# FP4 feed-forward layers worked tile by tile, and low bits of queries and keys issued in another order

## The diff under test

In the FP4 stages x is normalised for both halves first, and the two halves are quantised in alternating operations; ScalarE makes the clamped magnitude from which the rounding constant comes, in place of two VectorE operations with integer bits. Gate, up, silu, the product h, its quantisation, the transposes and the down product go tile by tile, each tile with its own PSUM banks. VectorE rounds every tile of h; GpSimd does only the last multiplication by the scale, for all tiles but the last of a stage, which VectorE does. The residual of stage 3 is added in three parts, and the row statistics of stage 4's normalisation follow it ahead of the barrier. The filler products are placed between the tiles. In stage 1 the low bits of k for n = 1 are made ahead of the sine product of q. In stage 4 the low bits of a group of q are one operation over 128 partitions, not two over 32, with a column of constants that is zero where the high bits stay, and two of the four masks of the first group are made after score steps 0 and 2.

```diff
 
+    def put(self, ins):
+
+        ins.then_inc(self.sem, 1)
+        self.n += 1
+        return self.n
+
+    def till(self, value):
+
+        self.e.wait_ge(self.sem, value)
+
 
 def build(nc, a, out):
     ctx = ExitStack()
...
-        WARM_LN, WARM_COPY, WARM_TOP8, WARM_QUANT, WARM_H, WARM_STEP = 3, 4, 5, (22, 14), (28, 10), 3
+        WARM_LN, WARM_COPY, WARM_TOP8, WARM_QUANT, WARM_H, WARM_STEP = 3, 4, 5, (22, 14), (7, 14, 13), 3
...
-            return buf[:, 1, k * I4 + cols.start:k * I4 + cols.stop]
+        NB4 = I4 // BLK
+
+
+        GATE_BANK, UP_BANK, DOWN_BANK = (2, 3, 0, 1), (4, 5, 6, 7), ((2, 2, 3, 0), (6, 7))
...
+            return k < FT[r] - 1
+
+        def pool_tiles(r, k):
+
+            return (FT[0] - 1) * r + k + 1
 
         def fp4_pe(e, r):
-            nt = UT[r]
-
-            def gate_up(p):
-
+            nt = FT[r] // 2
+
+            def x_t(p):
                 n = 2 * r + p
                 e.wait_ge(s_qx, n + 1)
                 at(e, s_fxT, n)
                 for k in range(nt):
                     last = e.transpose(PS[:, 0, k * P:(k + 1) * P], xn[:, nt * p + k, :], ident[:, :])
                 last.then_inc(s_fxt, 1)
-                if p == 0:
-                    keep_warm(e, 6, WARM_COPY - 1)
-                e.wait_ge(s_fxT, n + 1)
...
+                    last = e.matmul(PS[:, bank, cols:cols + D], f_hT[:, k // 2, k % 2, c, :], wd[:, c, :],
+                                    start=(c == 0), stop=(c == 2), skip_group_check=True)
                 last.then_inc(s_dn, 1)
 
             keep_warm(e, 6, WARM_QUANT[r])
-            for p in range(2):
-                gate_up(p)
-            keep_warm(e, 6, WARM_H[r])
-            for p in range(2):
-                down(p)
+            x_t(0)
+            keep_warm(e, 6, WARM_COPY - 1)
+            for k in range(2 if r == 0 else 1):
+                product(k, 0)
+                product(k, 1)
+            x_t(1)
+            keep_warm(e, 6, WARM_COPY - 1)
+            for k in range(2 if r == 0 else 1, FT[r]):
+                product(k, 0)
+                product(k, 1)
+            e.wait_ge(s_hx, f_tile(r, 0) + 1)
+            keep_warm(e, h_t_bank(0), WARM_H[r])
+            h_t(0)
+            e.wait_ge(s_hx, f_tile(r, 1) + 1)
+            if r == 0:
+                keep_warm(e, h_t_bank(1), 2)
+                h_t(1)
+                down(0)
+                down(1)
+                keep_warm(e, h_t_bank(0), WARM_H[2])
+                h_t(2)
+                keep_warm(e, 6, 2)
+                h_t(3)
+                down(2)
+                down(3)
+            else:
+                keep_warm(e, 1, 3)
+                down(0)
+                keep_warm(e, 1, 3)
+                h_t(1)
+                keep_warm(e, 1, 2)
+                down(1)
...
+            x_magnitude(0)
+            x_magnitude(1)
+            x_t(0)
+            silu(0)
             if r == 0:
+                silu(1)
+                x_t(1)
+                magnitude(0)
+                silu(2)
+                magnitude(1)
+                silu(3)
+                h_t(0)
+                h_t(1)
+                magnitude(2)
+                magnitude(3)
+                h_t(2)
+                h_t(3)
                 ln_table(e, 4)
+            else:
+                x_t(1)
+                silu(1)
+                magnitude(0)
+                magnitude(1)
+                h_t(0)
+                h_t(1)
...
+            def x_scaled(p, inverse):
+                v, (xs, mag, t), (sc, ri) = x_pair(r, p)
+                ch.till(inverse)
+                e.scalar_tensor_tensor(blocks(xs), blocks(v), 2.0 ** -22 - 1.0, bc(ri, ri.shape[-1]), ALU.mult, ALU.mult).then_inc(s_xx, 1)
+
+            def x_sum(p):
+                xs, mag, t = x_pair(r, p)[1]
+                e.wait_ge(s_xx, 2 * r + p + 1)
+                e.wait_ge(s_xa, 2 * r + p + 1)
+                return ch.put(e.scalar_tensor_tensor(t, mag, CLAMP, xs, ALU.max, ALU.add))
+
+            def x_round(p, total):
+                xs, mag, t = x_pair(r, p)[1]
+                ch.till(total)
+                return ch.put(e.scalar_tensor_tensor(xs, mag, CLAMP, t, ALU.max, ALU.subtract))
+
+            def x_done(p, rounded):
+                v, (xs, mag, t), (sc, ri) = x_pair(r, p)
+                ch.till(rounded)
+                e.tensor_tensor(blocks(v), blocks(xs), bc(sc, sc.shape[-1]), ALU.mult).then_inc(s_qx, 1)
...
+            def h_prod(k):
+                i = f_tile(r, k)
+                e.wait_ge(s_sg, i + 1)
+                e.wait_ge(s_up, i + 1)
+                e.tensor_tensor(h_product(k), h_buffer(f_sg4, k), h_product(k), ALU.mult).then_inc(s_hm, 1)
...
+            def h_scaled(k, inverse):
+                ch.till(inverse)
+                e.scalar_tensor_tensor(blocks(h_buffer(q_xs, k)), blocks(h_product(k)), 2.0 ** -22 - 1.0, bc(h_scales(k)[1], NB4),
+                                       ALU.mult, ALU.mult).then_inc(s_hx, 1)
+
+            def h_round(k):
+
+                e.wait_ge(s_hx, f_tile(r, k) + 1)
+                e.wait_ge(s_ha, f_tile(r, k) + 1)
+                xs, t = h_buffer(q_xs, k), h_buffer(q_m, k)
+                ch.till(ch.put(e.scalar_tensor_tensor(t, h_magnitude(k), CLAMP, xs, ALU.max, ALU.add)))
+                dst = xs if on_pool(r, k) else h_product(k)
+                e.scalar_tensor_tensor(dst, h_magnitude(k), CLAMP, t, ALU.max, ALU.subtract).then_inc(s_hr, 1)
+                if not on_pool(r, k):
+                    e.wait_ge(s_hr, f_tile(r, k) + 1)
+                    e.tensor_tensor(blocks(h_buffer(f_hq4, k)[:, 0:I4]), blocks(h_product(k)), bc(h_scales(k)[0], NB4), ALU.mult)\
+                        .then_inc(s_qhd, 1)
...
+            x_apply(0)
+            x_apply(1)
+            max0 = x_max(0)
+            max1 = x_max(1)
+            clamp0 = x_clamp(0, max0)
+            clamp1 = x_clamp(1, max1)
+            inverse0 = x_inverse(0, clamp0)
+            x_scaled(0, inverse0)
+            inverse1 = x_inverse(1, clamp1)
+            x_scaled(1, inverse1)
+            total0 = x_sum(0)
+            total1 = x_sum(1)
+            rounded0 = x_round(0, total0)
+            rounded1 = x_round(1, total1)
+            x_done(0, rounded0)
+            x_done(1, rounded1)
+            for k in range(0, FT[r], 2):
+                h_prod(k)
+                maxima = h_max(k)
+                h_prod(k + 1)
+                clamped = h_clamp(k, maxima)
+                maxima = h_max(k + 1)
+                inverse = h_inverse(k, clamped)
+                h_scaled(k, inverse)
+                clamped = h_clamp(k + 1, maxima)
+                inverse = h_inverse(k + 1, clamped)
+                h_scaled(k + 1, inverse)
+                h_round(k)
+                h_round(k + 1)
...
+                added = ch.put(residual(0, 2))
+                ch.till(added)
+                ln_tiles(e, x, range(0, 2))
+                for k in (2, 3):
+                    added = ch.put(residual(k, k + 1))
+                    ch.till(added)
+                    last = ln_tiles(e, x, range(k, k + 1))
+                last.then_inc(s_st, 1)
+            else:
+                for k in range(TO):
+                    residual(k, k + 1).then_inc(s_fin, 1)
 
         def fp4_pool(e, ch, r):
-            e.wait_ge(s_q1, r + 1)
-            quant_round(e, ch, r, "h", 0)
+            if r == 0:
+                ch(e.memset(f_hq[:, :, :, I4:I4P], 0.0))
+            for k in range(FT[r] - 1):
+                e.wait_ge(s_hr, f_tile(r, k) + 1)
+                e.tensor_tensor(blocks(h_buffer(f_hq4, k)[:, 0:I4]), blocks(h_buffer(q_xs, k)), bc(h_buffer(q_sc, k), NB4), ALU.mult)\
+                    .then_inc(s_qhp, 1)
 
 
 
@@ -1086,7 +1221,7 @@
                     if n == 2:
 
                         e.wait_ge(g_(1, "q_low"), 2)
-                    e.activation(Q4[:, n, :].bitcast(F32R), qk1_bank(n, 0), ACT.Copy, scale=qscale[:, n:n + 1])\
+                    e.activation(Q4[:, n, :].bitcast(F32R), qk1_bank(n, 0), ACT.Copy, scale=qsign[:, n:n + 1])\
                         .then_inc(g_(1, "q_high"), 1)
                 else:
                     e.activation(K4[:, n, :], qk1_bank(n, 1), ACT.Copy).then_inc(g_(1, "k_high"), 1)
@@ -1213,15 +1348,13 @@
                     e.tensor_tensor(K4[64:128, n, :], qk1_bank(n, 1)[64:128, :], K4[64:128, n, :].bitcast(F32), ALU.subtract)\
                         .then_inc(g_(1, "k_low"), 1)
                 else:
-                    for r0 in (32, 96):
-                        last = e.scalar_tensor_tensor(Q4[r0:r0 + 32, n, :], qk1_bank(n, 0)[r0:r0 + 32, :], qscale[r0:r0 + 32, n:n + 1],
-                                                      Q4[r0:r0 + 32, n, :], ALU.mult, ALU.subtract)
-                    last.then_inc(g_(1, "q_low"), 1)
-
-            def mask_first():
+                    e.scalar_tensor_tensor(Q4[:, n, :], qk1_bank(n, 0), qlow[:, n:n + 1], Q4[:, n, :], ALU.mult, ALU.subtract)\
```

(75 more changed lines are left out.)

158 lines of the change are left out of this document (62 added, 96 removed).

## The program it belongs to

```python
x = x + 0.5 * _L0_ffn_ref(_layernorm(x), ...)      # mixture of experts, 32 experts
x = x + _L0_attn_ref(_layernorm(x), ...)           # 16 heads of 64, rotary positions, distance bias
x = x + 0.5 * _L0_ffn_ref(_layernorm(x), ...)      # mixture of experts again
x = x + 0.5 * _L1_ffn_ref(_layernorm(x), ...)      # FP4 feed-forward
x = x + _L1_attn_ref(_layernorm(x), ...)           # 16 heads of 8, causal, slopes
x = x + 0.5 * _L1_ffn_ref(_layernorm(x), ...)      # FP4 feed-forward again

def fp4_quant_dequant(x):                          # blocks of 16 along the last axis
    scale = jnp.maximum(jnp.max(jnp.abs(xb), axis=-1, keepdims=True) / 6.0, 1e-12)
    xn = xb / scale
    idx = jnp.searchsorted(_MID, jnp.abs(xn))
    return (_GRID[idx] * jnp.sign(xn) * scale).reshape(shape)

def fp4_linear(x, w): return einsum('bsk,nk->bsn', fp4_quant_dequant(x), fp4_quant_dequant(w))
h = silu(fp4_linear(x, w_gate)) * fp4_linear(x, w_up)      # 128 -> 352
return fp4_linear(h, w_down)                               # 352 -> 128
```

## Baseline

| what | us |
|---|---|
| time, median of 3 runs | 324.22 (323.43 to 324.93) |
| time of the profiled execution | 325.15 |
| span of its slowest core (core 0) | 323.4 |
| PE, DVE, ACT, POOL busy, core 0 | 284.1, 208.4, 192.3, 71.7 |
| stage 3 on core 0: products with the identity after its barrier start / stage 4's start | 229.22 / 253.81 |
| stage 5 on core 0: the same start / start of the last residual | 304.22 / 321.16 |
| granted clock of PE in the stretches 229.0 to 300.0 and 304.0 to 323.4 | 1.00 |

### One profiled run, no edit

How to read it: one execution, slowest core, us unless ns; L and a number is a source line. 1 busy time by engine, 2 the same in 40 slices (tenths; PEclk the granted TensorE clock), 3 DMA queues, 4 the chain that set the end, 5 groups by cost and what they waited for, 6 DMA issues and landing times.

```text
span 323.4 us, 6549 instructions; the slowest of 8 cores (318.7 to 323.4 us)
## 1 busy us (share of the span) xinstructions
PE 284.1 (88%) x2349; PEld 198.5 (61%) x2349; DVE 208.4 (64%) x626; ACT 192.3 (59%) x426; POOL 71.7 (22%) x78
## 2 busy tenths in 40 slices
PE   4854778699979999999999998999989898998875
PEld 1621346574555756666675775848869767765754
DVE  3492373248777868586754434884798579777594
ACT  4530793248697877969697773400522557999511
POOL 6000000006553534525250110000005214300012
PEclk9995558789999999999999999999999999999999
DMA  7999999700784929697789999940200000000000
GB/s 169 315 329 348 330 330 314 255 1 27 152 151 85 172 70 205 159 223 144 183 164 311 286 337 343 343 171 4 83 1 2 0 1 2 0 2 2 2 2 16
DMA packets 14614, 48.80 MB, mean 151 GB/s; under 512 B 2198, under 2 KB 4566, under 8 KB 10486
## 3 DMA queue, kind: packets, MB, share of 16 engines
q1 hardware_dynamic: 14390, 48.26, 53.0%
q10 hardware_dynamic: 192, 0.12, 0.3%
HBM read 37.23 MB, written 0.13 MB: 116 GB/s over the span
## 4 chain that ended last, share of the span: by engine, by line
PE 61%; DVE 13%; DMA 11%; SPq 6%; issue 4%; ACT 3%; POOL 1%; POOLq 0%; DVEq 0%; ACTq 0%
DMA W<-in_w 11%; PE PS L893 11%; PE PS L910 9%; PE PS L269 5%; SPq L1408 5%; PE PS L845 4%; PE PS L846 4%; PE PS L866 4%; PE PS L940 3%; PE PS L316 3%; PE PS L299 2%; PE PS L839 2%; SPq L1404 2%; PE PS L1025 2%; PE PS L873 2%
## 5 line engine op out<-in xcount | busy, mean ns | idle before, releaser
L1049 ACT ACTIVATE scr<-SS,nmax 128x512 f32<-128x512 f32 (+1 forms) x96 | 65.6, 684 | 10.4 <-DVE nmax L1180 10.3
L893 PE MATMUL PS<-ident,scr 128*128 128x128 f32 x352 | 55.2, 276 | 1.4 <-ACT scr L1049 0.6
L893 PEld LDWEIGHTS PS<-ident,scr 128*128 128x128 f32 x352 | 41.1, 140 | 24.1 <-issue 17.5
L269 PE MATMUL PS<-ident 128*128 128x128 f32 x344 | 47.5, 290 | 3.2 <-DVEq L219 1.6
L269 PEld LDWEIGHTS PS<-ident 128*128 128x128 f32 x344 | 44.5, 203 | 6.6 <-DVEq L219 2.1
L1180 DVE CUSTOM_DVE_ANT_0 SS<-PS,W 128x512 f32<-128x512 f32 x64 | 43.4, 678 | 0.9 <-PE PS L839 0.7
L1160 DVE RECIPROCAL rsum<-sums 128x1 f32<-128x1 f32 x96 | 15.4, 162 | 28.9 <-PE PS L846 15.4
L299 PE MATMUL PS<-W,mTm 128*8 128x256 f32 x256 | 17.8, 425 | 9.3 <-DMA W<-in_w 8.5
L316 PE MATMUL PS<-W,hTm 128*8 128x128 f32 x512 | 19.9, 316 | 6.3 <-DMA W<-in_w 5.9
L803 ACT ACTIVATE PT_odd<-PS 128x512 f32<-128x512 f32 x32 | 18.9, 591 | 8.6 <-PE PS L893 8.6
L803 ACT ACTIVATE PT_even<-PS 128x512 f32<-128x512 f32 x32 | 18.9, 590 | 8.6 <-PE PS L893 8.6
(11 more groups left out here) (242 smaller groups left out, 550.1 us busy)
## 6 DMA issues: line engine op xcount, KB each, us to landing
W<-in_w SPq DMA_DIRECT2D x32, 1024.0 KB, 16.1
KH_odd<-gat SPq DMA_DIRECT2D x16, 128.0 KB, 3.2
KL_odd<-low_bits SPq DMA_DIRECT2D x16, 128.0 KB, 3.8
wqkv<-in_wqkv SPq DMA_DIRECT2D x1, 1536.0 KB, 39.0
KH_even<-gat SPq DMA_DIRECT2D x12, 128.0 KB, 3.2
KL_even<-low_bits SPq DMA_DIRECT2D x12, 128.0 KB, 4.0
QS_odd<-scr SPq DMA_DIRECT2D x8, 128.0 KB, 4.1
QS_odd<-low_bits SPq DMA_DIRECT2D x8, 128.0 KB, 4.2
```

The source lines that it names most:

```text
L269: e.matmul(PS[:, bank, 0:P], ident[:, :], ident[:, :], start=True, stop=True)
L893: last = e.transpose(PS[:, 2 + u % 2, k * P:(k + 1) * P], PP[:, u % 4, k * P:(k + 1) * P], ident[:, :])
L1049: e.activation(PP[:, u % 4, 0:wd_], scaled(U)[:, 0:wd_], ACT.Exp, bias=nmax[:, u % 4:u % 4 + 1], scale=-1.0, accum_out=sums[:, u % 4:u % 4 ...
```

## Forecast, written ahead of the run

Where the change acts, VectorE and the short relay behind it were taken to bound the FP4 stages, PE and the scoring relay the attentions. The terms 1.2 + 1.5 - 1.2 - 0.9 = +0.6 gave 324.8 us, range 322.0 to 327.2.

## Measured

Run time stayed within half a per cent, up by 0.5%.

The changed kernel took 325.46 us (median of 20 runs) and the kernel before, on the same chips, 324.34 us; some executions of either kernel are several per cent longer, with a low granted clock on one group of four cores, and over the others, which alone are compared here and below, the ratio is 1.005, with a 95% interval of 1.0029 to 1.007. That is 1.6 us slower.

A forecast was written before the change was run, and what follows sets the result against it.

The forecast's parts named there:

- the range given: Whole kernel: forecast of 324.8 us, with 322.0 to 327.2 us as the range.
- Stage 5, +1.5 us: Last FP4 stage: first product of h at 312.15 for 311.30, last residual at 322.7 for 321.16, +1.5 us.
- a longer sum on VectorE: FP4 stages: VectorE rounds instead of GpSimd, five operations of about 0.53 us and three small ones per tile, 3.1 us.
- a gap before the second tile: Stage 5: VectorE waits 1.3 us, as the second tile's gate and up come behind transposes and fillers.
- Stage 3, +1.2 us: FP4 stage 3: last quantised h at 252.8, not 249.5, a shorter tail, variances at 255.5 against 254.75, +1.2 us.
- in all 13.9 us with gaps: Stage 3, VectorE: four tiles of h at 3.1 us each, with gaps and the last scaling, take 13.9 us.
- some 2 us later than before: Stage 3: interleaving brings both halves of x out together, the first some 2 us later, the second 1.4 us earlier.
- now ahead of transposes that are ready: Behind stage 3's barrier: PE still runs its eight fillers, with the transposes behind them ready; stage +1.2 us.
- Stage 1, -1.2 us: Stage 1: SyncE's queue stacks q's low bits 1.3 us sooner, removing a 1.24 us stop before n = 1's scores.
- Stage 4, -0.9 us: Stage 4: each low-bits pair of 0.98 us becomes one operation of about 0.45 us; three of four count, -0.9 us.
- two masks of 0.29 us: Stage 4: two masks of 0.29 us move in, set against the shorter low-bits operations.
- The strongest way to the other side: FP4 stages: tile relay overlaps better, both level, attentions' gains kept, 322.1 us; faster by over 0.5% had chance 0.24.

## Review

### Why the prediction was right in its time, and where its steps were wrong

The forecast was 324.8 us, 0.6 us slower, from +1.2 us in stage 3, +1.5 us in stage 5, -1.2 us in stage 1 and -0.9 us in stage 4. The kernel became 1.6 us slower, within the range given. The time came out near by luck: errors in both directions met, and the clock's fall, which the forecast didn't have, made up for gains that it hadn't counted.

The main cause of the measured outcome is stage 5, the last FP4 feed-forward. With that stage alone put back as it was, the changed kernel took 321.68 us, 0.9948 of the time before instead of 1.005. All that the change does elsewhere makes the kernel 1.7 us faster (1.8 us by the stages in the traces), and stage 5 costs 3.3 us of the slowest core. Where the clock held it went from 16.94 us to 18.78 us, and the 1.84 us have three parts, the first two each by a run that adds that one edit, the third as what is left:

- 0.26 us: 14 filler products that wait for the first scaled h, and so end only after the quantised h is there. With them ahead of that wait the stage took 18.52 us.
- 0.68 us: filler products between the first tile's transposes, its down product and the second tile's transposes. With these as before too, the stage took 17.84 us.
- 0.9 us, the rest: the first tile's quantised h is ready 13.83 us after the stage's start, for 12.94 us before (GpSimd's last operation on it ends at 314.93 of 301.10, and at 317.16 of 304.22). Nothing else is left: in the run that took 17.84 us it was 3.91 us from the first tile's transposes to the last residual, and 3.94 us in the kernel before. VectorE works the two tiles alternately and waits in order for the second tile's up product, 0.88 us, before it goes on with the first. With the first tile taken first on VectorE, and the 14 fillers ahead of the wait, the first quantised h was ready at 11.93 us and the stage went from 18.52 to 17.29 us on all cores.

The clock is the fourth part. On three of eight cores PE's granted clock fell to its lower level within the 14 fillers, behind 2.0 us of idle time, and they took 5.02 us instead of 3.39 us; stage 5 took 20.40 us there. The slowest core sets the time, and one of those was the slowest (it had also reached stage 5 last, at 301.10). Set against the 1.8 us gained in the other stages, 1.84 us make the kernel level and 3.47 us make it 1.6 us slower: in the traces, the fall is the whole of the measured loss. No run holds the clock by itself in the changed kernel, so this last step is read from the traces and not shown by an experiment. The two levels are what the Trainium skill states on the page "TensorE: Matmul & The Clock Gate", section "What's actually happening": its table has an array clock of 1.2 GHz and one of 2.4 GHz. The trace agrees: the granted clock reads 0.50 and 1.00 here, and four filler passes take 1.06 us or 0.61 us.

Step by step:

- Stage 5, +1.5 us by a longer sum on VectorE and a gap before the second tile. The sign was right and the reason was not: the step that failed is the longer sum on VectorE. The first product of h came 7.1 us after the stage's start where the forecast had 7.9 us, the gap was 0.88 us where it had 1.3 us, and the last quantised h was ready at 14.45 us, as before (14.48 us), not at the 16.0 us that the forecast's terms add up to. The time was lost by the first tile's h, which came 0.9 us later than before, behind it in PE's order, where the forecast put nothing, and to the clock, which it did not count.
- Stage 3, +1.2 us. Wrong in sign: the stage got 0.54 us shorter, and counted as the forecast did, up to the transposes behind the barrier, 0.9 us (25.98 us for 26.89 us). The step that failed is "in all 13.9 us with gaps" for four tiles of h: from the first product to the last scaled tile they took 12.2 us (235.98 to 248.21). The first product also came 0.9 us sooner than I had it (8.80 us after the stage's start). I had added rows' durations end to end (and written of three small operations for each tile where there are two, of 0.17 and 0.28 us; the 3.1 us is right for two). A row's duration isn't the distance to the next start when the next operation doesn't need its result. VectorE of core 7 in stage 5 after the change:

```profile
312.93 0.51 DVE L799 SCALAR_TENSOR_TENSOR q_m<-PS,q_xs 128x352 f32<-128x352 f32 x1
313.47 0.53 DVE L801 SCALAR_TENSOR_TENSOR q_xs<-PS,q_m 128x352 f32<-128x352 f32 x1
313.91 0.52 DVE L799 SCALAR_TENSOR_TENSOR q_m<-PS,q_xs 128x352 f32<-128x352 f32 x1
```

  The second row needs the first and starts 0.54 us after it. The third belongs to the other tile, needs neither and starts 0.44 us after the second, before that one ends. Alternating two chains saves 0.1 us on each operation that would have had to wait. The quantised x gained by it too: the first half was ready for its transposes 6.3 us after the stage's start (233.50 of 227.18), for 5.2 us before, where I had put it some 2 us later than before. The Trainium skill, "VectorE: DVE Perf Modes", section "The DRAIN you can't avoid", says that the next operation waits until the pipeline of the last is empty, but that one that is not held starts earlier; the 0.44 us agree with that.
- The fillers behind the barrier, "now ahead of transposes that are ready", were seen rightly. After the change the transposes of stage 4 start 1.94 us after the barrier (253.16 of 251.22), when the 2.05 us of fillers are through; the first normalised rows were there earlier, since the statistics were done before the barrier. This keeps back part of what their move brings, 0.56 us of which are left at the first scores.
- Stage 1, -1.2 us, by q's low bits stacked 1.3 us sooner, which was to remove PE's stop before the scores of n = 1. The first half was right: the queue issued them 1.26 us sooner. But the scores came only 0.77 us sooner, and PE's stop stayed, 1.7 us for 1.8 us. The step that failed is from issue to landing, which took 4.7 us for 4.2 us on core 0. In the trace the DMA engines were busy throughout from 79.3 to 86.4, where before they had paused (from 82.7 to 83.5) and worked throughout only from 85.1 to 89.9. So the queue was free sooner, and, as it seems, the engines behind it were not. No run tried this.
- Stage 4, -0.9 us from shorter low-bits operations (three times 0.53 us less two masks of 0.29 us are 1.0 us, so the sum was 0.1 us off as well). Measured -0.50 us, and that from the earlier statistics: 0.56 us of gain stood before the first score step. The low-bits operations did shrink, from 0.98 to 0.48 us, but VectorE then waited up to 1.00 us for ScalarE's high bits, and the gain at the stage's end was no larger than at its first scores, so the step from a shorter operation to a shorter stage failed.

The strongest way to the other side, the tile relay overlapping better than counted and both FP4 stages level, was half right: stage 3 was that, and stage 5 was not. What stays open is which cores' clock falls in a given execution. PE's idle time just before the first tile's transposes, or before the fillers in front of them, doesn't settle it. With none (first tile first, 14 fillers) the clock held on all eight cores; with 0.8 us (first tile first, 10 fillers) it fell on one of four; with 1.4 us (the kernel before, and stage 5 put back) it held on all eight of two traces; with 1.8 us it fell on one of eight in one run and on three in another; with 2.0 us (the changed kernel) on three; and with 2.7 us (10 fillers ahead of the wait) on all eight. The fillers behind the gap were not the same in these runs.

### What to carry to other kernels

When work is cut into tiles to shorten a relay, the filler products that keep PE's clock have to be placed again: each stands in PE's order and holds whatever is behind it, and each that is taken away may cost the clock (with 10 for 14 fillers ahead of the wait, and fewer between the tiles, it fell on all eight cores). Ask of each at what time its end and the input of the next real product come. Work two tiles alternately on one engine to hide its own waits, but don't let the first tile's chain wait for the second tile's input. For chains that alternate, count starts from a row to the next that doesn't need it, not durations.

### What the runs showed of the hardware

Behind a gap of 2.0 us in PE's work the granted clock fell to its lower level on three of eight cores and held on five, though all eight ran the same instructions at the same distances (PE was busy 7.54 of the 11.0 us up to the gap's end on a core of either kind). The fall came behind the gap, while PE was already busy again: 0.55 us behind it on core 7 of the changed kernel, and 1.5 us on core 0 with the fillers moved, where the transposes behind the gap ran at full speed (0.52 us for three) and the down product behind them took 1.40 us for 0.94 us.

The two levels are not all that was granted: in the run with the first tile first and 10 fillers, four of the eight cores had a granted clock of 0.81 from 270 us to the end, and 28 filler passes took 4.02 us there, for 3.39 us at the higher level. An operation of VectorE that needs nothing from the one ahead of it started 0.44 us after it, and one that does 0.54 us after it, both with rows of some 0.52 us.
